# Extra products of the identity in TensorE's waits: before layer 0's experts, and between attention and experts of layer 1

**Trace summary.** One profiled execution on the slowest core, in us unless ns is written; L12 is line 12 of the kernel. 1 busy time (PEld: TensorE's weight loads), 2 busy tenths in 40 slices (PEclk: granted clock), 3 DMA queues, 4 the chain that ended last, 5 costly groups with the idle time before them and its releaser, 6 DMA issues.

```text
span 992.0 us, 21201 instructions
## 1 busy us (share of the span) xinstructions
PE 830.3 (84%) x6058; PEld 710.6 (72%) x6058; DVE 558.5 (56%) x1924; ACT 392.7 (40%) x1374; POOL 408.9 (41%) x467
## 2 busy tenths in 40 slices
PE   5899999789999998999999999854999998998300
PEld 4788887589999996677777777633988887787300
DVE  3666666512121123587878778641766666665288
ACT  1222222321111114655656665502766665565200
POOL 3100000031111002136676666562777777777600
PEclk9799999789999997899999999965999999999755
DMA  8123223489999972993233322238888887888397
GB/s 265 69 80 112 90 96 111 169 264 328 328 314 318 340 266 61 292 300 107 106 112 110 107 102 107 102 123 286 262 279 260 258 257 246 265 259 261 122 422 317
DMA packets 125103, 205.29 MB, mean 207 GB/s; under 512 B 13392, under 2 KB 100688, under 8 KB 122960
## 3 DMA queue, kind: packets, MB, share of 16 engines
q1 hardware_dynamic: 100880, 143.31, 44.8%
q0 software_dynamic: 19712, 56.65, 15.7%
q10 hardware_dynamic: 4416, 4.20, 1.3%
HBM read 132.93 MB, written 71.17 MB: 206 GB/s over the span
## 4 chain that ended last, share of the span: by engine, by line
PE 49%; DVE 17%; issue 11%; POOL 9%; DMA 8%; ACT 4%; DVEq 1%; SPq 1%; POOLq 0%; ACTq 0%
PE PS L739 10%; POOL routed L1848 7%; PE PS L749 5%; PE PS L974 4%; PE PS L981 4%; DVE R L1714 4%; PE PS L612 4%; DMA routed<-Q,idx_y 3%; PE PS L630 3%; PE PS L861 3%; PE PS L814 3%; ACT R L1152 2%; DMA R<-in_down 2%; PE PS L959 2%; DVE R L1488 2%
## 5 line engine op out<-in xcount | busy, mean ns | idle before, releaser
L1848 POOL DMA_INDIRECT routed<-Q,idx_y x192 | 187.1, 974 | 73.6 <-issue 46.3
L1805 POOL DMA_INDIRECT queue<-Q,slot x128 | 125.6, 981 | 78.2 <-DVE nmax L1482 49.7
L1152 ACT ACTIVATE R<-PS,nmax 128x154 f32<-128x154 f32 x256 | 108.4, 547 | 63.9 <-DVE nmax L1482 63.9
L974 PEld LDWEIGHTS PS<-Q 128*128 128x128 f32 x768 | 115.6, 193 | 25.1 <-ACT Q L1217 8.0
L974 PE MATMUL PS<-Q 128*128 128x128 f32 x768 | 119.5, 279 | 9.8 <-issue 5.5
L981 PE MATMUL PS<-R,Q 128*128 x384 | 118.3, 390 | 8.1 <-ACT Q L1223 5.1
L739 PEld LDWEIGHTS PS<-R 128*128 128x128 f32 x992 | 118.0, 196 | 6.0 <-issue 4.6
L739 PE MATMUL PS<-R 128*128 128x128 f32 x992 | 119.0, 279 | 2.9 <-DMA R<-in_down 1.8
L1677 DVE COPY Q<-R 128x256 f32 x192 | 60.5, 315 | 49.6 <-PE PS L974 29.8
L959 PE MATMUL PS<-ident,Q 128*128 128x128 f32 x384 | 74.5, 277 | 14.6 <-DMA Q<-queue 14.6
L1760 POOL TENSOR_TENSOR rstd<-var_eps,neg_half 128x1 f32<-128x1 f32 x32 | 17.7, 554 | 159.9 <-DVE var_eps L1312 159.7
(11 more groups left out here) (269 smaller groups left out, 1568.2 us busy)
## 6 DMA issues: line engine op xcount, KB each, us to landing
Q<-queue SPq DMA_DIRECT2D x192, 192.0 KB
R<-in_gate_up SPq DMA_DIRECT2D x31, 1024.0 KB, 6.6
R<-routed SPq DMA_DIRECT2D x16, 1024.0 KB, 18.2
R<-in_down SPq DMA_DIRECT2D x31, 512.0 KB, 8.8
queue<-pads SPq DMA_DIRECT2D x16, 768.0 KB, 3.6
R<-in_W_up SPq DMA_DIRECT2D x16, 512.0 KB, 7.3
R<-in_W_down SPq DMA_DIRECT2D x8, 1024.0 KB, 11.2
routed<-R SPq DMA_DIRECT2D x31, 128.0 KB
```

What stands on the lines that cost most here:

```text
L974: i = pe.matmul(bank(2 + p)[:, 0:P], w_now[:, p, c, :], x1T[:, p, c, :], start=(c == 0), stop=(c == KC - 1))
L1152: i = act.activation(prob[:, g % 2].rearrange("p (k h) -> p h k", h=HG)[:, h, :], src, ACT.Exp, bias=nmax2[:, g % 2, h:h + 1], accum_out=d ...
L1805: pool.indirect_dma_start(out=queue1, out_offset=bass.IndirectOffsetOnAxis(ap=slot1[:, t * TOP1 + k:t * TOP1 + k + 1], axis=0), in_=pay[:, ...
L1848: pool.indirect_dma_start(out=routed1, out_offset=bass.IndirectOffsetOnAxis(ap=idx_y[:, a:a + 1], axis=0), in_=y1[:, k], in_offset=None).t ...
```

**Old kernel.**

- median of three runs: 992.81 us (991.91 to 999.23)
- the profiled execution's own time: 993.83 us
- its span, first to last instruction: 992.0 us
- PE busy: 830.3 us, 84%, 6058 matmuls
- DVE busy: 558.5 us, 56%
- ACT busy: 392.7 us, 40%
- POOL busy: 408.9 us, 41%
- mean granted TensorE clock: 0.923

**Task.**

```python
x = x + L0_xattn(layernorm(x), ctx, ctx, mask, ...)   # one head, softmax over 154 keys
x = x + L0_ffn(layernorm(x), ...)    # 16 experts, best one of each token, plus a shared FFN
x = x + L1_xattn(ctx, ctx, layernorm(x), ...)  # 16 heads of 16, exp feature map of width 32
x = x + L1_ffn(layernorm(x), ...)    # 64 experts, best eight of each token, plus a shared FFN
```

**Modification.** A new function puts `n` products of the identity with itself on TensorE. They write to PSUM bank 3, signal no semaphore, and nobody reads them. Calls of it are placed at eleven points: seven products ahead of `x0_T(0, 0)`, the first step of layer 0's experts on PE, and 42 in nine groups and then `KEEP` = 46 between the end of the loop over `attention1` and the experts of layer 1. No wait is added and nothing is moved. PE takes them in program order: the products of a group begin when the work before them is through, and run while PE would be waiting for the step after them.

```diff
+    KEEP = 46
...
+            def keep_clock(n):
+
+                for _ in range(n):
+                    pe.matmul(bank(3)[:, 0:P], ident[:, :], ident[:, :], start=True, stop=True)
+
...
             pe.wait_ge(S("vb"), 1)
             pe.wait_ge(S("vl"), 1)
+            keep_clock(7)
             x0_T(0, 0)
             group_loop(pe, GROUPS0, experts0)
...
             for t in range(NT):
                 attention1(t)
             t = NT - 1
+            keep_clock(5)
             shared1(t - 1)
             ranks1(t - 1)
+            keep_clock(2)
             inv_T(t)
+            keep_clock(4)
             project(t)
+            keep_clock(12)
             xn4_T(t)
+            keep_clock(2)
             logits1(t)
+            keep_clock(8)
             shared1(t)
             ranks1(t)
+            keep_clock(4)
 
 
             pe.wait_ge(S("sel_total"), 2)
             pe.matmul(bank(0)[0:E1, 0:1], sel_sum[:, 0:E1], ones16[:, 0:1], start=True, stop=True).then_inc(S("count1_ps"), 1)
+            keep_clock(2)
             pe.wait_ge(S("tiles1"), nth("tiles1", 1))
             pe.matmul(bank(1)[0:E1, 0:1], triinc[0:E1, 0:E1], tiles16[0:E1, 0:1], start=True, stop=True).then_inc(S("end1_ps"), 1)
+            keep_clock(3)
             pe.wait_ge(S("active1"), nth("active1", 1))
             pe.matmul(bank(2)[:, 0:NX1], expert_rep[:, :], active1[0:E1, :], start=True, stop=True).then_inc(S("expert1_ps"), 1)
             pe.wait_ge(S("shift1"), nth("shift1", 1))
             pe.matmul(bank(0)[0:1, 0:NX1], tiles_of[0:E1, 3:4], active1[0:E1, :], start=True, stop=True).then_inc(S("row1_ps"), 1)
+            keep_clock(KEEP)
```

**After the run.** The edit saved 0.61% of the run time.

Ten runs of the changed kernel gave a median of 987.25 us (984.37 to 990.78), ten of the kernel before 993.66 us (991.24 to 999.23). The ratio is 0.9939, with a 95% interval from 0.9923 to 0.9955: faster by 0.6%. The forecast of 988.8 lies 1.6 us above the median, and the median inside its range.

What follows compares the result with a forecast made beforehand. Layer 1's experts were taken as bound by POOL's scatters, so an earlier first scatter counts fully. Layer 1's groups give 4.0 us, KEEP 0, layer 0 0: 992.8 - 4.0 = 988.8 us, range 985.0 to 990.8.

Steps and rivals of the forecast that it cites:

- The mechanism of the groups: Between layer 1's attention loop and experts, fillers fit the waits, hold the full clock and shorten steps by 4.1 us.
- How much reaches the experts: Of 4.1 us won before layer 1's experts, 4.0 reach them, as full DMA covers the last write's landing; bounds 3.3, 4.1.
- POOL's bound: In layer 1, POOL's first queue write of the last tile starts 3.3 us earlier, the lower bound of the gain.
- can't shrink: The full-DMA stretch from 669 to 682 us, starting with the `W_down` load, keeps its length and moves by 4.1 us.
- KEEP costs and brings nothing: Before layer 1's experts, 46 fillers end 5.0 us before the first expert tile, so the clock falls again; taken as 0.
- 0 and 1.7: Bounds in us for KEEP's gain up to layer 1's first scatter, the upper one if the clock were held.
- Layer 0 was taken at 0: Seven fillers ahead of layer 0's experts would not raise the clock earlier because of holes behind them; bounds -0.2 and 3.0 us.
- A rise before layer 0's experts: Rival: the seven fillers raise the clock near 202.4 us, saving 2.3 us more, for 986.5 us; chance 0.14.
- signs of being wrong: Clock falling inside the groups, fillers delaying a signalled step, or the start of either layer's experts running at 1.00.
- The cost of the fillers: Layer 0's seven fillers run at the low clock from 196.44 to 199.6 us, 3.1 us, ending before the turn at 199.79.
- The slower rival: Identity products do not hold the clock, so layer 1's fillers outlast their waits, 11.4 us later, 1004.2 us; chance 0.08.
- Lost in the DMA: Rival: before layer 1's experts the landing does not follow, for instance as earlier `W_down` slows writes; 992.8 us, chance 0.05.

Runs made afterwards that it cites:

- wdown_behind: Changed kernel with SP loading the three late `W_down` pieces only after all queue writes have landed; 994.85 us in one run.
- bridge58: Changed kernel with KEEP moved behind PE's loads of the expert numbers and raised from 46 to 58; 988.26 us, ratio 0.9951 to the kernel before.
- l0_only: Changed kernel keeping only the seven products ahead of layer 0's experts; 990.72 us, ratio 0.9974 to the kernel before.
- bridge56: Changed kernel with four products ahead of PE's loads of the expert numbers and 56 behind, replacing KEEP; 988.21 us, ratio 0.9943 to the kernel before.
- more_bridge: Changed kernel plus 20 products in layer 0's attention start, six in layer 1's attention setup, and 4 and 56 around the expert-number loads; 988.08 us.
- no_keep46: Changed kernel without the 46 products of KEEP; 987.02 us, ratio 0.9946 to the kernel before.

**Why the prediction was right, and where a term was off.**

**The mechanism of the groups was right.** The clock is at 1.00 through all of them, the waits are filled and the steps shrink as written. From the loop's end to the `W_down` load it is 19.9 - 15.9 = 4.0 us, forecast 4.1. No filler stood in the way: a group's product costs 10.35 / 92 x 2 = 0.225 us by the weight loads of L702, forecast 0.223, and `shared1` still waits 0.39 us behind the eight products ahead of it.

**How much reaches the experts was mis-sized.** "I take 4.0, because the stretch of full DMA covers the landing of the last write" is the step. The seven kernels that have the groups, no bridge and `W_down` in its old place reach the first turn 35.0 to 35.9 us behind the loop, and the two without groups 38.5 and 38.7: between 2.6 and 3.7, and 3.0 between the two main profiles. This is POOL's bound, which I had at 3.3: the last queue write leaves 29.2 - 26.1 = 3.1 us earlier (26.1 in every kernel with the groups), and its landing follows it, 5.91 us before and 6.12 after. The reason that I gave is half right. `wdown_behind` shows that `W_down` does hold the landing up, by 3.5 us. But the stretch that "can't shrink" grew: from the load to the landing it was 676.26 + 5.91 - 666.97 = 15.2 us, and now it is 666.76 + 6.12 - 656.61 = 16.3. The last write waits for `W_down`'s bytes, and the load came 0.9 us more ahead of it, and yet it landed no sooner behind its issue. Two rows bear on it: the load now takes SP 3.16 us to issue and not 2.28, and one write more starts beside it, so that POOL's queue moved 1.99 MB from 656 to 674 us where it moved 1.77 from 666 to 683. Neither was tested, and the cause stays open.

**KEEP costs and brings nothing, as forecast.** The idle behind it was forecast at 5.0 us and is 5.86; the clock falls in it. Without KEEP the time is the same. The size of the term, "0 and 1.7", fits the bridges: a held clock is worth 6.4 - 5.1 = 1.3 us up to the first scatter against the changed kernel. Against the others without a bridge it is 0.6 to 1.9, for there the clock rises 3.2 to 6.2 us behind the first turn, and a later rise goes with a later scatter (5.7 to 7.1 us).

**Layer 0 was taken at 0 and brought 2.8.** The step that failed is "I take 0, since the start of dense work that counted before, behind the same hole, was 201.02". It took the 5.94 us from the first dense product to the rise as fixed and let them begin at the first expert product. In eight of eleven profiles with the seven products the rise came 3.2 to 3.8 us behind the first of them (between 199.7 and 202.4), at the turn or in the hole behind it and ahead of the first expert product, and the tile took 3.81 us. Ahead of the turn there was no hole left: it follows the fillers at once. In the other three, all with added products in the start stage, the rise came 8.3 to 9.4 us behind the first filler, in the expert tile. That is the rival "A rise before layer 0's experts", beyond its 2.3 and near the bound of 3.0 that I had worked out for it. With it came one of the signs of being wrong that the prediction names: the start of layer 0's experts runs at 1.00. The cost of the fillers was forecast right: they ran from 196.14 to 199.47 (forecast 196.44 to 199.6), and the turn behind them was not late (3.8 us behind the start of POOL's first gather, before and after).

The gain does not come in all of it to the end. Of an earlier start the stage keeps what the weights allow, and the waits for them go from none (changed) to 3.8 us (`bridge58`) in these profiles. `l0_only` as a whole is 992.64 - 990.72 = 1.9 us faster, with an interval of the ratio that allows 0.9 to 4.4.

**The sum.** The two errors are of opposite sign: 988.8 + 1.0 (layer 1) - 2.8 (layer 0) = 987.0, and 987.25 was measured. The total was close in part because of that, and so by luck. It also started from a median of 992.81 in three runs, where the ten runs beside the changed kernel gave 993.66: measured against measured the win was 6.4 us, not 4.0.

**The slower rival** did not come, since identity products hold and raise the clock, even as turns. But its mechanism was real: `bridge58`, `bridge56` and `more_bridge` are cases in which fillers ran for a time at 1.2 GHz, cost twice there and outlast the wait that was to cover them. There the turn came 1.6 to 2.5 us later and not 11, as only one block, and not every group, was late. (The terms of that rival, 2.6, 1.4, 1.0 and some 2, make 7.1 and not 6.5, so its time should have been 1004.8.) **"Lost in the DMA"** did not come either: the issue of the writes kept its pace of 1.28 us beside `W_down`.

**What to carry to other kernels.**

A product that nobody reads can be worth its place where the work before a bound stage consists of short steps with waits between them: sum what each step costs at the low clock, and count what the last of several releasers lets through, which here was POOL's queue and not the step that PE sped up. Fillers that are to hold a clock must follow the work before them closely and end before the signal: behind idle stretches of 2.2 to 3.5 us the clock fell ahead of them or among them, and cover turned into delay. Fillers that are to raise it need a wait that is long enough for them at the low price, as ahead of layer 0's experts. Look through the whole profile for other low stretches in front of dense work: here a place that the change had not touched brought as much again as one of its halves.

**What the runs showed of the hardware beyond what I expected.**

- A rise that was got ahead of time at one place came late again when work was added 150 us earlier: with products in the start stage the clock in layer 0's experts rose at 204.0 to 205.7 in three profiles of three, without them (and with the seven in front of the experts) at 199.7 to 202.4 in eight of eight. PE's work from the fillers to the tile is the same in both. What ties the rise to the earlier work was not tried.
- How long PE had been idle when the clock fell differs a lot: 3.9 us in the changed kernel (from 670.3 to 674.2), 0.8 us in `no_keep46` (from 660.5 to 661.3, behind small products with short waits), and in `bridge56` it fell 1.0 us after 2.61 us of idle had ended. The 2.5 us that I read at the end of the kernel before was one case of these and no rule.
- PE stands for 2.2 to 2.6 us while it loads the numbers of the first experts into registers (2.56 in `bridge58`, 2.61 and 2.19 in the other two bridges). In the changed kernel this lies within the wait for the landing; moved ahead of the fillers, it costs the clock.
